# Attention stages with 16-wide heads: four heads at a time, on four row tiles and four column tiles

### What does this kernel compute?

```python
# second block (C = 256, 16 heads of 16)
q, k, v = heads(layernorm(x) @ sa_wqkv)            # 112 queries, 112 keys
wei = softmax(where(causal & keys, q @ k.T * C**-0.5, -inf))
result = x + merge(wei @ v) @ sa_wproj + sa_bproj
q2 = heads(layernorm(result) @ ed_wq); k2, v2 = heads(layernorm(ctx) @ ed_wkv)   # 375 keys
result = result + merge(softmax(q2 @ k2.T * C**-0.5) @ v2) @ ed_wproj + ed_bproj
# last block
Q = heads(rmsnorm(x) @ Wq); K = heads(rmsnorm(ctx) @ Wk); V = heads(rmsnorm(ctx) @ Wv)
out = rmsnorm(x + merge(softmax(where(mask, Q @ K.T * 16**-0.5, -inf)) @ V) @ Wo)
```

### Which lines change?

The 16-wide stages get functions of their own that work on groups of four heads. The queries of a group stand in four row tiles of 32 rows, each with the rows of one head and the rows of its neighbour set to zero, and four products write to four PSUM banks. The values of a head stand in a 32-wide block, and four products write to four column tiles. The two banks beside the score banks, which carried projections, now take scores, so projections use one bank. In masked self attention one instruction handles four heads: mask and maximum on VectorE, subtraction of the maximum on GpSimd, exponential on ScalarE, the sum on VectorE, the scaling on GpSimd, the copy of transposes on ScalarE. In cross attention half of the copies of transposes move from VectorE to ScalarE, and the normalization of the context moves from VectorE to GpSimd. Transposes and values follow one group behind the scores in cross attention, two groups in masked self attention. The stages with 64-wide heads keep their work.

```diff
         self.CW = S if self_kv else CW
         self.scale = {"sa": 0.125, "ca": 0.125, "xl": 0.125, "dsa": D ** -0.5, "ded": D ** -0.5, "rms": hd ** -0.5}[name]
-        self.schedule()
+        if hd == 64:
+            self.schedule()
+        else:
+            self.lag = 2 if self_kv else 1
+            self.order = ([("X", 0), ("QK", 0), ("QK", 1), ("V", 0), ("V", 1)] if self_kv else
+                          [("X", 0), ("C", 0), ("C", 1), ("Q", 0), ("K", 0), ("V", 0), ("Q", 1), ("K", 1), ("V", 1)])
+            self.index = {j: n for n, j in enumerate(self.order)}
+
+    def bank(self, job):
+
+        return self.index[job] % self.nj if self.hd == 64 else NJ - 1
+
+    def own_jobs(self, n, place):
+
+        if self.self_kv:
+            return [("V", 1)] if (n, place) == (1, 3) else []
+        return [("V", 1)] if (n, place) == (0, 3) else []
+
+    def next_jobs(self, into, n, place):
+
+        if into.self_kv:
+            table = {(2, 0): [("X", 0)], (2, 3): [("QK", 0)], (3, 0): [("QK", 1)], (3, 3): [("V", 0)]}
+        elif self.self_kv:
+            table = {(2, 0): [("X", 0)], (2, 1): [("C", 0)], (2, 2): [("C", 1)], (2, 3): [("Q", 0)],
+                     (3, 0): [("K", 0)], (3, 3): [("V", 0), ("Q", 1), ("K", 1)]}
+        else:
+            table = {(1, 1): [("X", 0)], (1, 2): [("C", 0)], (1, 3): [("C", 1)], (2, 0): [("Q", 0)],
+                     (2, 1): [("K", 0)], (2, 3): [("V", 0)], (3, 0): [("Q", 1)], (3, 1): [("K", 1)]}
+        return table.get((n, place), [])
 
...
-
-        psS = [ctx.enter_context(nc.psum_tensor(f"ps_scores{k}", [P, 512], F32)) for k in range(2)]
+        zero = sb("zero", [P, J])
+
+        psS4 = ctx.enter_context(nc.psum_tensor("ps_four", [P, 2048], F32))
+        psS16 = [psS4[:, 512 * k:512 * (k + 1)] for k in range(4)]
+        psS = psS16[0:2]
+        psJ = psS16[2:4]
         psT = [ctx.enter_context(nc.psum_tensor(f"ps_turned{k}", [P, 512], F32)) for k in range(2)]
-        psO = ctx.enter_context(nc.psum_tensor("ps_out", [P, 512], F32))[:, 0:D]
-        psJ = [ctx.enter_context(nc.psum_tensor(f"ps_job{k}", [P, 512], F32)) for k in range(NJ)]
-
-        psA = {16: psJ[NJ - 1][:, 0:S], 64: psT[0][:, NC * S:(NC + 1) * S]}
+        psO_bank = ctx.enter_context(nc.psum_tensor("ps_out", [P, 512], F32))
+        psO = psO_bank[:, 0:D]
+        psJ.append(ctx.enter_context(nc.psum_tensor(f"ps_job{NJ - 1}", [P, 512], F32)))
+        four = psS4[:, :].rearrange("p (g k) -> p g k", g=4)
+
+        psA = {16: psO_bank[:, D:D + S], 64: psT[0][:, NC * S:(NC + 1) * S]}
         psF = [psO, psJ[NJ - 1]]
 
...
-        vz = W[:, :].rearrange("p (c h f) -> p c h f", c=NC, h=H)
+        vz = W[:, 0:1536].rearrange("p (c h f) -> p c h f", c=NC, h=H)
+        pt8 = W[:, 1536:1536 + 8 * NC * S].rearrange("p (k n) -> p k n", k=8)
+        tb4 = W[:, 4224:4224 + 4 * J].rearrange("p (k n) -> p k n", k=4)
+        pb8 = v64[:, 0:8 * J].rearrange("p (k n) -> p k n", k=8)
+
+        ptg = W[:, 1536:1536 + 16 * S].rearrange("p (n g k) -> p n g k", n=4, g=4)
+        tbg = W[:, 4224:4224 + 16 * S].rearrange("p (n g k) -> p n g k", n=4, g=4)
+        pbg = v64[:, 0:16 * S].rearrange("p (n g k) -> p n g k", n=4, g=4)
         fxT = ffx[:, 0:448].rearrange("p (k n) -> p k n", k=KD)
...
+        def turning(s, b, before, n):
+
+            out = []
+            if before:
+                lag = before[0].lag
+                if before[0] is s:
+                    out += [(*before, 4 + n - lag)] if n < lag else []
+                elif n == 0:
+                    out += [(*before, k) for k in range(4 - lag, 4)]
+            if s and n >= s.lag:
+                out.append((s, b, n - s.lag))
+            return out
+
+        def jobs16(s, b, upcoming, n, place):
+
+            own = [(s, b, j) for j in s.own_jobs(n, place)] if s else []
+            return own + ([(*upcoming, j) for j in s.next_jobs(upcoming[0], n, place)] if upcoming else [])
+
+        def heads16(n):
+
+            t, u = n // 2, n % 2
+            return [8 * t + 2 * g + u for g in range(4)]
 
...
+            def context_norm(s, bb):
+
...
+            def attn16(s):
+
+                def probs_scaled(s, b, n):
+
+                    wait(pool, s, "recips", b, n + 1)
+                    half = n % 2 * 4
+                    if s.self_kv:
+                        nc.gpsimd.tensor_tensor(pbg[0:S, n, :, :], pbg[0:S, n, :, :],
+                                                rr8[0:S, half:half + 4].unsqueeze(2).to_broadcast([S, 4, S]),
+                                                ALU.mult).then_inc(sems["normed"], 1)
+                        return
+                    carry_wait(pool)
+                    for g in range(4):
+                        k = half + g
+                        nc.gpsimd.tensor_scalar(pb8[0:S, k, :], pb8[0:S, k, :], rr8[0:S, k:k + 1], 1.0,
+                                                ALU.mult, ALU.mult).then_inc(sems["normed"], 1)
+
+                def lower(s, b, n):
+
+                    wait(pool, s, "maxed", b, n + 1)
+                    half = n % 2 * 4
+                    nc.gpsimd.tensor_tensor(tbg[0:S, n, :, :], tbg[0:S, n, :, :],
+                                            mx8[0:S, half:half + 4].unsqueeze(2).to_broadcast([S, 4, S]),
+                                            ALU.subtract).then_inc(sems["lowered"], 1)
+
+                def turn(s, b, before, upcoming):
+                    for n in range(4 if s else 1):
+                        if s and s.self_kv:
+                            lower(s, b, n)
+                        if n == 0 and before:
+                            probs_scaled(*before, 3)
+                        elif n:
+                            probs_scaled(s, b, n - 1)
+                        if n == 0 and upcoming:
+                            power(*upcoming)
+                            if not upcoming[0].self_kv:
+                                context_norm(*upcoming)
+                        if n == s_residual(s) and s.name != "rms":
+                            residual(s, b)
...
+            def attn16(s):
...
+                def exp(s, b, i):
+
+                    k = i % 8
+                    wait(act, s, "maxed", b, i + 1)
+                    wait(act, s, "turned", b, back(s, b, i - 7))
+                    nc.scalar.activation(pb8[0:S, k, :], tb4[0:S, i % 4, :], ACT.Exp, bias=mx8[0:S, k:k + 1], scale=-1.0,
+                                         accum_out=rs8[0:S, k:k + 1]).then_inc(sems["exped"], 1)
+
+                def exp_four(s, b, n):
+
+                    wait(act, s, "lowered", b, n + 1)
+                    wait(act, s, "turned", b, n - 3)
+                    nc.scalar.activation(pbg[0:S, n, :, :], tbg[0:S, n, :, :], ACT.Exp).then_inc(sems["exped"], 1)
+
+                def turned_copy(s, b, i):
+
+                    wait(act, s, "turned", b, i + 1)
+                    if s.self_kv:
+                        wait(act, s, "pv", b, i - 3)
+                        copy(ptg[0:S, i, :, :], psT[i % 2][0:S, 0:4 * S].rearrange("p (g k) -> p g k", g=4)).then_inc(sems["turned_out_a"], 1)
+                        return
+                    wait(act, s, "pv", b, back(s, b, i // 4 - 1))
+                    copy(pt8[0:CW, i % 8, :], psT[1][0:CW, 0:NC * S]).then_inc(sems["turned_out_a"], 1)
+
+                def att(s, b, n):
+
+                    if n % 2 == 0:
+                        return
+                    wait(act, s, "pv", b, n + 1)
+                    wait(act, s, "projected", b, 0)
+                    copy(at[:, n // 2, :], psA[16]).then_inc(sems["att_out"], 1)
+
+                def jobs(s, b, upcoming, n, place):
+                    for job in jobs16(s, b, upcoming, n, place):
+                        if not job[0].on_dve(job[2]):
+                            evac(*job)
+
+                def turn(s, b, before, upcoming):
+                    for n in range(4 if s else 1):
+                        due_t = turning(s, b, before, n)
+                        if n == 0 and before and before[0].self_kv and before[0] is not s:
+                            for s_, b_, k in due_t:
+                                turned_copy(s_, b_, k)
+                                att(s_, b_, k)
+                            due_t = []
+                        if s and not s.self_kv:
+                            exp(s, b, 4 * n)
+                        jobs(s, b, upcoming, n, 0)
+                        if s and not s.self_kv:
+                            exp(s, b, 4 * n + 1)
+                        for s_, b_, k in due_t[:1]:
+                            turned_copy(s_, b_, k if s_.self_kv else 4 * k + 1)
+                        jobs(s, b, upcoming, n, 1)
+                        if s:
+                            if s.self_kv:
+                                exp_four(s, b, n)
+                            else:
+                                exp(s, b, 4 * n + 2)
+                                exp(s, b, 4 * n + 3)
```

(220 more changed lines are left out.)

245 lines of the change are left out of this document (165 added, 80 removed).

### What did one profiled run look like?

One profiled execution on the slowest core, in us unless ns is written; L12 is line 12 of the kernel. 1 busy time (PEld: TensorE's weight loads), 2 busy tenths in 40 slices (PEclk: granted clock), 3 DMA queues, 4 the chain that ended last, 5 costly groups with the idle time before them and its releaser, 6 DMA issues.

```text
span 2017.8 us, 45992 instructions
## 1 busy us (share of the span) xinstructions
PE 1820.3 (90%) x12684; PEld 1352.6 (67%) x12684; DVE 1126.3 (56%) x4123; ACT 891.0 (44%) x2881; POOL 652.1 (32%) x1003
## 2 busy tenths in 40 slices
PE   4999999999998878899999988999999997799997
PEld 3777677777776756667777656666666665566765
DVE  1444555555555236667777554565655553477776
ACT  1444444444443234544444445555555542244443
POOL 0222222222222113333433244544554541133332
PEclk8889999999999878889999999999999988899999
DMA  7900003000000210000000043333433320000000
GB/s 176 193 9 0 0 28 107 8 8 8 8 0 5 94 60 1 3 9 21 14 15 30 11 144 101 105 97 109 125 105 108 105 71 20 9 17 11 15 11 19
DMA packets 72660, 99.83 MB, mean 49 GB/s; under 512 B 10264, under 2 KB 69502, under 8 KB 72062
## 3 DMA queue, kind: packets, MB, share of 16 engines
q1 hardware_dynamic: 72574, 98.78, 18.1%
HBM read 63.20 MB, written 35.56 MB: 49 GB/s over the span
## 4 chain that ended last, share of the span: by engine, by line
PE 72%; issue 9%; DVE 6%; ACT 5%; DMA 4%; POOL 2%; SPq 1%; DVEq 1%; ACTq 0%; POOLq 0%; PEldq 0%
PE ps_job L1340 32%; PE ps_scores L1456 10%; PE ps_turned L1464 9%; PE ps_scores L1453 5%; PE ps_out L1497 5%; PE ps_job L1483 5%; PE ps_turned L1483 4%; DMA skew_xl<-bd_stage 2%; DVE biased L1150 1%; PE ps_out L1340 1%; ACT probs L891 1%; DMA skew_sa<-biased 1%; PE ps_job L1374 1%; ACT bd_stage L814 1%; DVE ctx_z L1015 1%
## 5 line engine op out<-in xcount | busy, mean ns | idle before, releaser
L774 POOL TENSOR_SCALAR probs<-probs,rr 112x375 f32<-112x375 f32 (+1 forms) x768 | 401.3, 523 | 1079.6 <-DVE rr L1155 1079.2
L891 ACT ACTIVATE probs<-biased,mx 112x375 f32<-112x375 f32 (+1 forms) x640 | 332.9, 520 | 613.1 <-DVE mx L1150 590.1
L960 DVE COPY probs_T<-ps_turned 125x336 f32<-125x336 f32 (+1 forms) x768 | 322.5, 420 | 190.9 <-PE ps_turned L1464 186.9
L1464 PE MATMUL ps_turned<-ident,probs 112*125 112x112 f32 (+1 forms) x1792 | 336.5, 281 | 31.6 <-ACT att_T L814 19.1
L1464 PEld LDWEIGHTS ps_turned<-ident,probs 112*125 112x125 f32 (+1 forms) x1792 | 259.8, 183 | 128.9 <-issue 33.9
L1456 PE MATMUL ps_scores<-kT,qz 128*112 128x375 f32 (+1 forms) x768 | 274.2, 443 | 12.4 <-DVE mx L1150 11.0
L1150 DVE CUSTOM_DVE_ANT_0 biased<-ps_scores,w 112x375 f32<-112x375 f32 x256 | 138.7, 542 | 145.4 <-PE ps_scores L1453 144.8
L739 POOL TENSOR_TENSOR bd_stage<-bd_stage,content_mask 112x486 f32<-112x486 f32 x128 | 168.3, 1334 | 96.3 <-DVE bd_stage L1063 96.3
L1453 PE MATMUL ps_scores<-kT,qz 64*112 64x375 f32 (+1 forms) x768 | 146.9, 460 | 11.9 <-DVE mx L1150 11.9
L960 DVE COPY kT<-ps_job 128x375 f32<-128x375 f32 (+1 forms) x192 | 96.1, 501 | 107.5 <-PE ps_job L1340 106.7
L1456 PEld LDWEIGHTS ps_scores<-kT,qz 128*112 128x112 f32 x768 | 115.5, 186 | 51.2 <-DVE mx L1150 16.3
(11 more groups left out here) (159 smaller groups left out, 3173.9 us busy)
## 6 DMA issues: line engine op xcount, KB each, us to landing
skew_xl<-bd_stage SPq DMA_DIRECT2D x128, 212.6 KB, 2.8
w<-skew_xl SPq DMA_DIRECT2D x128, 164.1 KB, 2.6
ctx_in<-in_ctx SPq DMA_DIRECT2D x32, 375.0 KB
skew_ca<-ff_out SPq DMA_DIRECT2D x1, 3402.0 KB, 38.5
w<-skew_ca SPq DMA_DIRECT2D x1, 2625.0 KB, 26.3
region_b<-in_L_xattn_sa_wkv SPq DMA_DIRECT2D x1, 2048.0 KB, 9.7
region_a<-in_L_xattn_ca_wkv SPq DMA_DIRECT2D x1, 2048.0 KB, 29.3
region_b<-in_L_xattn_ff_w SPq DMA_DIRECT2D x2, 1024.0 KB, 6.9
```

Source lines behind the costliest of these rows:

```text
L774: nc.gpsimd.tensor_scalar(pb[0:S, k, 0:s.NK], pb[0:S, k, 0:s.NK], rr[0:S, k:k + 1], 1.0, ALU.mult, ALU.mult).then_inc(sems["normed"], 1)
L891: nc.scalar.activation(pb[0:S, k, 0:s.NK], src, ACT.Exp, bias=mx[0:S, k:k + 1], scale=1.0 if s.bias == "none" else -1.0, accum_out=rs[0:S, ...
L960: return nc.vector.tensor_copy(out, in_)
L1464: last = pe.transpose(psT[h % 2][0:s.CW, c * S:(c + 1) * S], pb[0:S, h % 4, c * s.CW:(c + 1) * s.CW], ident[0:S, 0:S])
```

### What were the times without the change?

| what | value |
|---|---|
| time, median of 3 runs | 2012.53 us (2008.02 to 2015.04) |
| the profiled execution's own time | 2020.07 us, span 2017.8 us |
| busy share PE, DVE, ACT, POOL | 90%, 56%, 44%, 32% |
| chain that ended last | 72% on PE |
| spreading of queries in masked self attention (2 per batch) | 12 in the stretch 740 to 860 us |
| context normalized in the first cross attention, two batches in a row | 999.76 us and 1030.93 us |
| GpSimd adding two 112x486 tiles (L739) | 1334 ns |
| VectorE bias pass over 112x375 (L1150) | 542 ns |

### What did the forecast say?

TensorE was taken to bound cross attention, and engines waiting on each other masked self attention. 2012.5 us less 19 in cross attention and 24 in masked self attention gave 1970 us, range 1900 to 2015.

### Faster or slower?

The edit cost 4.5% of the run time.

| kernel | median | ratio to the kernel before, 95% interval | clock of the profiled run |
|---|---|---|---|
| before | 2013.78 us | 1 | 0.955 |
| changed | 2104.53 us (2094.08 to 2111.1) | 1.045 (1.0395 to 1.0505) | 0.889 |

What follows compares the result with a forecast made beforehand.

Steps and rivals of the forecast that it cites:

- what the tiles save: Cross attention: four row tiles about 1.0 us for four heads against some 2.9; about 7.5 us of TensorE work saved per batch.
- that a loop would close: Cross attention: next four scores wait behind value products, these for ScalarE's last copy, that behind its fourth exponential; 7.5 us a group.
- the length of a group, 7.5 us: Cross attention: exponentials 3.1, copies 1.0, values 1.0, projection 0.8, scores 0.5, bias 0.6, handovers 0.5; 30 us a batch.
- the clock, taken as 1.00 in the likeliest case: Cross attention: TensorE's profiled clock was 1.00; the likeliest case had 7.5 us a group, 30 us a batch.
- the strongest way to the other side: Cross attention's idle TensorE gets clock 0.84: group 8.1 us, loss 21 us, no masked gain, 2033 us; slower 0.11.
- masked self attention, 3 us less a batch: Masked self attention: grouped, TensorE's order takes about 16 us of 20; with loss at the ends 3 us a batch, 24 us.

### Why was the prediction wrong?

**The main cause.** In cross attention the change makes every group of four heads wait for one round trip through TensorE, VectorE and ScalarE, and TensorE, idle for a part of it, runs at a lower clock. The changed kernel took 2104.53 us where 1970 had been forecast. The forecast had the round trip, but took it as 7.5 us for a group, 30 us for a batch of one sequence, at the full clock; a batch took 35.6 us, 31.2 before the change. That is 5.6 us over the forecast in each of 16 batches, some 90 of the 134 us. TensorE takes the next group's scores only behind the value products of the group before; those wait for ScalarE's last copy, which stands behind the group's fourth exponential. TensorE waited 36.3 us of a stretch of 180 us there, and its clock in the cross attention stages fell from 1.00 to 0.82 and 0.81. With nothing but the order on TensorE changed, so that the scores go ahead of the value products, the wait fell from 36.3 to 6.6 us, the clock rose to 0.94 and 0.95, and the kernel took 2016.28 us, 0.9985 of the time before, against 1.045 for the change as it was made.

**How the loss divides.** With dummy products put into TensorE's waits the clock of the last cross attention rose from 0.81 to 0.98 and its batch fell from 35.6 to 31.8 us, while the batch before the change took 31.2. So 3.8 of the 4.4 us lost per batch of this stage came by the clock, and the loop by itself cost 0.6 at most: it ate the whole saving of TensorE work and little more. For the first cross attention the division is not shown. There the dummy products raised the clock from 0.82 to 0.91 and a batch fell only from 35.6 to 35.1 us, but they also took time of their own: in a kernel in which VectorE copies the projected keys out of their bank behind the bias passes of a group, and not between them, a batch took 32.1 us without them and 33.8 us with them, at clocks of 0.92 and 0.91. For the whole kernel the dummy products took the ratio from 1.045 to 1.0183; of the 37.1 us between the two profiled executions 9.1 lie in masked self attention, which has none of them. In the stretches below the clock is 0.50 in one and 1.00 in the other, which are TensorE's levels of 1.2 and 2.4 GHz. One and the same projection of values, twelve records, took 2.85 us at 0.50 and 1.50 us at 1.00. The chain of what released what, then the windows (length, busy us of PE, PEld, DVE, ACT and POOL, clock, DMA share, GB/s):

```profile
1002.57 1.35 PE ps_out L1812 x24
1003.91 2.85 PE ps_job L1659 x12
...
1020.73 0.78 PE ps_out L1812 x24
1021.51 1.50 PE ps_job L1659 x12
1023.01 0.83 PE ps_four L1776 x8
1023.85 0.63 PE ps_job L1659 x4
1024.47 0.65 PE ps_turned L1792 x6
1025.13 1.44 PE ps_job L1659 x4
```
```profile
1002.00:1004.00 2.00, 1.43 (x25) 1.10 (x25) 0.33 (x2) 0.51 (x3) 1.46 (x2) 0.50 0.00 0
...
1020.00:1022.00 2.00, 1.27 (x29) 1.10 (x30) 0.18 (x1) 0.94 (x4) 1.24 (x3) 1.00 0.33 114
```

The Trainium skill, in "TensorE: Matmul & The Clock Gate", section "What's actually happening", says that "the default state is throttled, and activity releases the throttle"; the run with dummy products agrees: with nothing added but these products the clock of the last cross attention rose to 0.98.

**Right: what the tiles save.** The prediction took four row tiles at 1.0 us for four heads and four column tiles at 0.8 to 1.2 us. The trace has 0.90 and 0.78 us at the full clock. The Trainium skill, in "TensorE: Matmul & The Clock Gate", section "Measured speedup vs the span model", has a measured 3.07 times for four row tiles; here four times the 0.81 us of one head before, over 0.90 us, is 3.6 times. The prediction had put the four heads before at 2.9 us, without a row for it, and so TensorE's saving somewhat too small.

**Right: that a loop would close.** The prediction said that the next scores would stand behind the value products, these behind ScalarE's last copy, and this behind the fourth exponential. With the scores moved ahead of the value products, the wait was nearly gone, and so was the loss.

**Wrong: the length of a group, 7.5 us.** At the full clock one group took 7.55 us and the next, longer one 8.75 us, and a batch of the last cross attention took 31.8 us with the clock held near 1.00, where 30 had been forecast. Two things were missed. VectorE stops between the second and third bias pass of two groups in four, 0.74 us for TensorE's projection of keys and 0.55 us for its copy; with that copy made later, and the clock held up, a batch took 30.4 us. And the first bias pass began only 1.16 us after the scores did, behind the 0.90 us of all four, where 0.5 had been counted.

**Wrong, and the step that decided: the clock, taken as 1.00 in the likeliest case.** Of the 5.6 us that a batch of the last cross attention took over the forecast, 3.8 are the clock's by the run with dummy products. The prediction had a lower clock only as the strongest way to the other side. The level it gave there was nearly right (0.84, measured 0.82 and 0.81), though borrowed from another stage, and the price too small: a group of 8.1 us and 21 us in all, which by its own terms, (4 x 8.1 - 31.2) x 16, is 19.2. Measured in the last cross attention, a group took 35.6 / 4 = 8.9 us, and seven of its batches alone cost 31.0 us more than before the change. One reason is in the chain above: in that group of 8.75 us the loop runs through 5.8 us of TensorE (values, projection, scores, two more projections and transposes), where the prediction had counted 2.3. A lower clock stretches such pieces: at 0.50 the value products took 1.35 us instead of 0.78, the projection 2.85 instead of 1.50.

**Wrong: masked self attention, 3 us less a batch.** It gave 1.0 us a batch (19.3 to 18.3), at a clock of 0.67. The same instructions of this stage took 17.0 us a batch at a clock of 0.78 and 19.2 at 0.54 in other runs (with the scores moved ahead in cross attention, and with all copies on VectorE there), and 16.9 us at 0.80 with the keys copied later in cross attention. So the grouping gave between 0.1 and 2.4 us a batch, more where the clock was higher. The 3 us were not reached in any run, and why the clock of this stage differs from run to run is open.

**Not counted: the ends of stages.** The start of the last cross attention became 12.0 us longer, its end 6.9. At its start the projections pass through a single bank at a clock of 0.50 (1785 to 1793 us), each behind the copy of the one before; the chain has 2.88 us for one projection of keys and 2.94 us for one of values:

```profile
1785.55 2.88 PE ps_job L1659 x4
1788.43 0.02 issue
1788.45 0.56 DVE kT L1186
1789.01 0.04 issue
1789.06 2.94 PE ps_job L1659 x12
```

How much of the 12.0 us is the single bank, how much the move of the context's normalization to GpSimd (0.48 us for each of three pieces in this stage, against 0.35 us on VectorE) and how much the clock was not tried. In the first cross attention such a piece takes 1.22 us on GpSimd, against 0.41 us on VectorE.

### What carries over to other kernels?

When a change takes work off the engine that bounds a stage, follow one group around all engines in the order in which each of them issues, and look for a wait that was hidden before: here the next scores stood behind a result of the last exponential, and moving them ahead of it turned 1.045 into 0.9985; with VectorE's copy of the projected keys made later as well it was 0.9867 (0.9827 to 0.9906), 1985.28 us. Price TensorE's idle time twice, once as the wait and once as the clock of everything else it does, because the second was the larger part in the last cross attention here. Coarser groups also make every small thing between two of their steps, such as a copy that waits for a projection, a stop for the whole group.

### What was not expected of the hardware?

With dummy products in TensorE's waits the kernel was 54 us faster: TensorE's busy time in a stretch of 140 us of the last cross attention rose from 107.8 to 122.0 us, and a batch fell from 35.6 to 31.8 us. Where the keys were copied later and the waits were short, the same products cost time (1.0132 with them, 1.0058 without). The clock of a stage with unchanged instructions, masked self attention, was 0.54, 0.67, 0.78 and 0.80 in different kernels, with batches of 19.2, 18.3, 17.0 and 16.9 us; the cause of these differences was not looked for.
